# Two attention layers of a decoder block as one program on one core

**Profile.** How to read it: one execution, slowest core, us unless ns; L and a number is a source line. 1 busy time by engine, 2 the same in 40 slices (tenths; PEclk the granted TensorE clock), 3 DMA queues, 4 the chain that set the end, 5 groups by cost and what they waited for, 6 DMA issues and landing times. The chain is left out here.

```text
span 4625.9 us, 66773 instructions
## 1 busy us (share of the span) xinstructions
PE 4153.1 (90%) x21492; PEld 2421.7 (52%) x21492; DVE 2547.5 (55%) x4031; ACT 1699.0 (37%) x3116; POOL 1743.2 (38%) x1232
## 2 busy tenths in 40 slices
PE   5899899989999984899989998999999499999998
PEld 3443643454365423644554355436543377777776
DVE  2564455346545633477557655755674455555554
ACT  1354154425534540244335433442344222222222
POOL 2213222412232112276427633762473244444443
PEclk9999999989999997899999999999999699999998
DMA  2221222132223204322332143224220400000000
GB/s 86 63 63 48 79 67 64 49 92 51 51 79 79 59 24 152 77 42 56 114 101 49 49 146 83 42 61 143 67 48 9 148 22 29 33 28 29 28 28 12
DMA packets 136667, 294.91 MB, mean 64 GB/s; under 512 B 19888, under 2 KB 38192, under 8 KB 136304
## 3 DMA queue, kind: packets, MB, share of 16 engines
q1 hardware_dynamic: 125808, 273.07, 21.9%
q10 hardware_dynamic: 10496, 17.31, 1.0%
HBM read 145.87 MB, written 43.25 MB: 41 GB/s over the span
## 5 line engine op out<-in xcount | busy, mean ns | idle before, releaser
L1103 ACT ACTIVATE probs<-half 128x512 f32<-128x512 f32 x2048 | 1112.7, 595 | 1013.7 <-PE half L907 465.7
L904 PE MATMUL half<-stack 97*128 97x512 f32 x2048 | 876.5, 492 | 64.3 <-ACT probs L1103 28.7
L1334 DVE TENSOR_REDUCE mx<-wide 128x1 f32<-128x1024 f32 x512 | 601.9, 1220 | 554.2 <-PE wide L865 547.7
L1330 DVE CUSTOM_DVE_ANT_0 wide<-wide,mask_q 128x1024 f32<-128x1024 f32 x512 | 617.6, 1248 | 279.0 <-PE wide L865 261.7
L865 PE MATMUL wide<-stack 96*128 96x512 f32 x2048 | 652.8, 434 | 90.1 <-DVE mx L1330 39.4
L904 PEld LDWEIGHTS half<-stack 97*128 97x128 f32 x2048 | 374.7, 194 | 675.3 <-ACT probs L1103 318.0
L769 POOL TENSOR_TENSOR psums<-psums,probs 128x1024 f32<-128x1024 f32 x232 | 550.0, 2390 | 157.6 <-ACT probs L1103 138.3
L1720 PE MATMUL work_e<-w_in_e,x_e 128*128 128x512 f32 x2304 | 573.7, 401 | 19.1 <-DVEq L1976 11.3
L848 PE MATMUL acc<-probs,v 128*32 128x512 f32 x4096 | 552.3, 609 | 3.0 <-ACT u L1072 3.0
L865 PEld LDWEIGHTS wide<-stack 96*128 96x128 f32 x2048 | 389.2, 197 | 215.3 <-DVE mx L1330 66.6
L1720 PEld LDWEIGHTS work_e<-w_in_e,x_e 128*128 128x128 f32 x2304 | 429.8, 191 | 120.8 <-issue 20.8
(11 more groups left out here) (235 smaller groups left out, 4753.5 us busy)
## 6 DMA issues: line engine op xcount, KB each, us to landing
stack<-qk SPq DMA_DIRECT2D x336, 256.0 KB, 4.9
y<-x SPq DMA_DIRECT2D x8, 2048.0 KB, 8.7
x<-y SPq DMA_DIRECT2D x8, 2048.0 KB, 7.6
x_t<-xts ACTq DMA_DIRECT2D x16, 1024.0 KB, 6.0
mstage<-mask SPq DMA_DIRECT2D x32, 512.0 KB, 4.4
mstage<-mask_t SPq DMA_DIRECT2D x32, 512.0 KB, 4.1
stage<-x_t SPq DMA_DIRECT2D x24, 512.0 KB, 3.7
stack<-first SPq DMA_DIRECT2D x48, 256.0 KB, 5.0
```

The source lines that it names most:

```text
L904: last = pe.matmul(bank[:, :], stack[0:3 * DH + 1, s, 2 + h, kt * P:(kt + 1) * P], stack[0:3 * DH + 1, s, h, c * CH:(c + 1) * CH], start=T ...
L1103: act.activation(probs[:, kt % 2 * 2 + h, c * CH:(c + 1) * CH], bank[:, :], ACT.Exp, scale=SCALE).then_inc(free, 1)
L1330: dve.tensor_tensor_reduce(bank[:, :], bank[:, :], mask_q[:, t, :], 1.0, -3e38, ALU.add, ALU.max, mx[:, p % 3, n:n + 1]).then_inc(free, 1)
L1334: dve.tensor_reduce(mx[:, p % 3, n:n + 1], bank[:, :], AX.X, ALU.max).then_inc(free, 1)
```

**Starting point.**

| what | value |
|---|---|
| time, median of 3 runs | 4634.78 us (4632.2 to 4635.7) |
| the profiled execution's own time | 4627.98 us |
| its span | 4625.9 us, granted TensorE clock 0.952 |
| TensorE matmul (PE) busy | 4153.1 us, 90% |
| VectorE (DVE) busy | 2547.5 us, 55% |
| ScalarE (ACT) busy | 1699.0 us, 37% |
| GpSimd (POOL) busy | 1743.2 us, 38% |

**Reference program.**

```python
def attn(x):                                    # layer 1
    inner, outer, v = heads(x @ Wi), heads(x @ Wo), heads(x @ Wv)
    a = softmax(inner @ outer.T / sqrt(32)) * sigmoid(x @ Wa + ba)[q] * sigmoid(x @ We + be)[k]
    a = a / (a.sum(-1) + 1e-8)
    return turned(a @ v) @ Wout                 # a fixed rotation and scale of each head
def xattn(x, ctx, mask):                        # layer 2
    q, k, v = heads(x @ Wq.T + bq), heads(ctx @ Wk.T + bk), heads(ctx @ Wv.T + bv)
    s = where(mask == 0, -1e9, q @ k.T / sqrt(32))
    return softmax(s) @ v @ Wo.T + bo
x = layernorm(x + attn(x)); x = layernorm(x + xattn(x, ctx_1024, mask))
x = layernorm(x + expert_attention(x))          # layer 3: 16 experts, causal
```

**Patch.** Layer 1's call of `attention` keeps its arguments, and layer 2's call writes one program for both in five sections: the projections of layer 1's batch 0; a loop over three batches of layer 1; the pairs of layer 1's last batch with the projections of layer 2's batch 0; a loop over three batches of layer 2; the pairs of its last batch. The tiles of layer 1 that layer 2 doesn't use share the place of the masks. Of the 16 mask conversions at the turn, four stand in the last pair and the others behind V, output and K steps (`mask_places`). GpSimd sums V's eight row tiles (`vsum`), and `CS` multiplies the sum alone. In a round with three maxima they are put one by one between the score tiles, and the third behind `pv`. Layer 2's reciprocal is four pieces of 128 columns in place of two of 256, so `norm` has seven steps. The bias `bo` is added tile by tile, in the last batch in turn with the context tiles. All constants of both layers are loaded at the start. `expert_layer` only names its sections anew. The core of the diff:

```diff
             misc = due
-            due = []
             rate = MAXIMA[p][kt]
-            for n in range(rate):
-                m = ahead.pop(0)
-                if n == 2:
-                    continue
-                steps.append(m)
-                if m[2:] == (1, TT - 1):
-                    due.append(("mneg", m[1]))
-            late = [m] if rate == 3 else []
-            parts = block_parts(masked, *before) if before[0] >= 0 else ()
+            units_ = [ahead.pop(0) for n in range(rate)]
+            due = [("mneg", m[1]) for m in units_ if m[2:] == (1, TT - 1)]
+            parts = block_parts(att, *before) if before[0] >= 0 else ()
             if not rate:
                 steps += [("pv", *before, part) for part in parts[:1]]
                 parts = parts[1:]
-            steps += [("st", p, kt, 1, c) for c in range(NC_)]
-            steps += misc
-            for m in late:
-                steps.append(m)
-                if m[2:] == (1, TT - 1):
-                    due.append(("mneg", m[1]))
+            if rate == 3:
+                steps += [units_[0], ("st", p, kt, 1, 0), units_[1], ("st", p, kt, 1, 1)] + misc
+            else:
+                steps += units_ + [("st", p, kt, 1, c) for c in range(NC_)] + misc
+            late = units_[2:]
...
-            if not masked and nxt and p == 7 and kt in (5, 6):
+            if nxt == 0 and p == 7 and kt in (5, 6):
                 steps.append(("EX", kt - 5))
-            if masked and nxt and p == 7:
+            if nxt == 1 and p == 7 and kt < (TT if masked else HALF):
                 steps += [("mask", kt), ("mload", kt + 2)]
-            steps += [("pv", *before, part) for part in parts]
+            steps += [("pv", *before, part) for part in parts] + late
...
+def mask_places():
+
+    place = {("pv", n): n for n in range(4)}
+    place.update({("V", 3 + n): 4 + n for n in range(5)})
+    place.update({("out", 1 + 2 * n): 9 + n for n in range(4)})
+    place.update({("K", n): 13 + n for n in range(3)})
+    return place
+
+
+def section_steps(att, nxt):
 
     steps = []
     first = [("sm", 0, h, t) for h in range(2) for t in range(TT)]
+    change = att == 0 and nxt == 1
+    mask_at = mask_places()
+
+    def masks(kind, n):
+
+        if change and (kind, n) in mask_at:
+            m = mask_at[kind, n]
+            return [("mask", m)] + ([("mload", m + 2)] if m + 2 < 2 * TT else [])
+        return []
...
-        if masked and nxt:
-            steps.append(("bo",))
+    if att is not None:
+        if att == 1 and nxt is not None:
+            steps += [("bo", t) for t in range(TT)]
         steps += [("ct", t) for t in range(4)]
-        if masked and not nxt:
-            steps.append(("bo",))
+        if att == 1 and nxt is None:
+            steps += [("bo", 0), ("bo", 1)]
         for t in range(TT):
-            if nxt and t < 2:
+            if nxt is not None and t < 2:
                 steps += [("split", "wk", t), ("load", "wq", t)]
             steps.append(("out", t))
+            steps += masks("out", t)
             if t + 4 < TT:
                 steps.append(("ct", t + 4))
...
+            ks[0].append(("vsum",))
...
+    ios = (WAITING.pop(0), io)
+    plans = [Plan(number, att, nxt, loop, section_steps(att, nxt)) for number, (att, nxt, loop) in enumerate(
+        ((None, 0, False), (0, 0, True), (0, 1, False), (1, 1, True), (1, None, False)))]
...
+                    elif kind == "vsum":
+                        for t in (TT - 2, TT - 1):
+                            half_emptied(pool, sec, ("V", t))
+                            alone(pool)
+                        half_emptied(pool, sec, ("out", TT - 1))
+                        alone(pool)
+                        rows_ = lambda t: v[:, t, :, :].rearrange("p h d -> p (h d)")
+                        pool.tensor_tensor(vsum[:, :], rows_(0), rows_(1), ALU.add)
+                        for t in range(2, TT):
+                            pool.drain()
+                            pool.tensor_tensor(vsum[:, :], vsum[:, :], rows_(t), ALU.add)
+                        pool.drain().then_inc(pool_split, 1)
                     elif kind == "bo":
-                        pool.wait_ge(const_in, 16 * CONSTS)
-                        pool.wait_ge(res_in, residuals.upto(sec, ("res",)) * 16)
-                        alone(pool)
-                        for t in range(TT):
-                            pool.tensor_tensor(y[:, t, :], y[:, t, :], bo[:, :], ALU.add)
-                            pool.drain()
-                        pool.engine_nop().then_inc(bo_added, 1)
+                        t = step[1]
+                        if t == 0:
+                            pool.wait_ge(res_in, residuals.upto(sec, ("res",)) * 16)
+                            alone(pool)
+                        pool.tensor_tensor(y[:, t, :], y[:, t, :], bo[:, :], ALU.add)
+                        pool.drain().then_inc(bo_added, 1)
...
                     elif kind == "CS":
                         j = step[1]
+                        pe.wait_ge(pool_split, pool_splits.upto(sec, ("vsum",)))
                         for h in range(4):
-                            for t in range(TT):
-                                last = pe.matmul(bank[DH * h:DH * (h + 1), 0:1], v[:, t, 4 * j + h, :],
-                                                 ones[:, 0:1], start=(t == 0), stop=(t == TT - 1))
+                            a = DH * (4 * j + h)
+                            last = pe.matmul(bank[DH * h:DH * (h + 1), 0:1], vsum[:, a:a + DH], ones[:, 0:1],
+                                             start=True, stop=True)
...
-                        elif part < 3:
-                            some = u[:, 1, (part - 1) * CH // 2:part * CH // 2]
+                        elif part < 5:
+                            some = u[:, 1, (part - 1) * CH // 4:part * CH // 4]
                             dve.reciprocal(some, some)
                             dve.drain()
                         else:
-                            c = part - 3
+                            c = part - 5
                             a = 2 * DH * (p % 2)
...
                                   .then_inc(over_in[p % 2], 16)
 
-            run(Section(0, None, False, True, lists[0]))
+            run(Section(plans[0]))
             with sp.Fori(0, B - 1) as i:
-                run(Section(1, i, True, True, lists[1]))
-            run(Section(2, None, True, False, lists[2]))
-            sp.wait_ge(stored, 1 + B * 16)
+                run(Section(plans[1], i))
+            run(Section(plans[2]))
+            with sp.Fori(0, B - 1) as i:
```

More of the change, by code:

```diff
@@ L140, in section_steps @@
         steps += [("load", "xk", 2), ("load", "xk", 3), ("split", "xk", 2), ("split", "xk", 3)]
[L141 to L145, removed]
+        steps += [("turn_in",), ("EX", 0), ("EX", 1)]
     tail = [[] for _ in range(TT)]
-    if att:
-        tail[0] += [] if masked else [("sel", PAIRS - 1)]
-        for n in parts:
+    if att is not None:
+        tail[0] += [("sel", PAIRS - 1)] if att == 0 else []
+        for n in range(1 if att == 0 else 7):
             tail[n + 1].append(("norm", PAIRS - 1, n))
-    if nxt:
-        if not masked:
+    if nxt is not None:
+        if nxt == 0:
             steps += [("over_out",), ("AP",)]
[L154 to L157, removed]
+        if att is None:
+            for n in range(5):
+                tail[n].append(("turn", n))
+            tail[5].append(("turn_out",))
         for t in range(TT):
             steps.append(("V", t))
-            if masked:
+            if att == 1:
                 steps += [("mask", TT + t)] + ([("mload", TT + t + 2)] if t < TT - 2 else [])
-            steps += tail[t]
+            steps += masks("V", t) + tail[t]
         steps += [("load", "wk", 0), ("load", "wk", 1)]
@@ L217, in section_steps, with __init__ @@
         steps += [("xt", t) for t in range(TT)]
-    rows = list(steps)
-    if att and nxt:
+    if att == nxt:
         for kinds, name in ((WIDE_KINDS, "wpad"), (HALF_KINDS, "xpad")):
-            if sum(s[0] in kinds for s in rows) % 2:
-                rows.append((name,))
-    return rows
+            if sum(s[0] in kinds for s in steps) % 2:
+                steps.append((name,))
+    return steps
+class Plan:
+    def __init__(self, number, att, nxt, loop, steps):
+        self.number, self.att, self.nxt, self.loop, self.steps = number, att, nxt, loop, steps
@@ L226, with __init__ @@
 class Section:
-    def __init__(self, number, i, att, nxt, steps):
-        self.number, self.i, self.att, self.nxt, self.steps = number, i, att, nxt, steps
+    def __init__(self, plan, i=None):
+        self.number, self.att, self.nxt, self.loop, self.steps = plan.number, plan.att, plan.nxt, plan.loop, plan.steps
+        self.i = i
         one = lambda b: bass.ds(b, 1)
[L232 to L237, removed]
@@ L240 @@
-class Count:
-    def __init__(self, lists, test):
```

(156 more changed lines are left out.)

399 lines of the change are left out of this document (186 added, 213 removed).

**Estimate beforehand.** TensorE, busy 90% of the span, was taken to bound both attention layers. The terms 75 + 32 + 7 + 10 - 3 gave 121 us, so 4635 - 121 = 4514 us, between 4480 and 4548 us.

**After the run.** The edit saved 3.0% of the run time.

The changed kernel takes 4491.45 us (median of 4 runs, 4487.94 to 4496.87), the kernel before 4633.49 us (4 runs, 4625.6 to 4635.7). The ratio is 0.9697 with a 95% interval of 0.9683 to 0.9711. The two profiled spans differ by 4625.9 - 4491.5 = 134.4 us; the profiled execution of before was among its fastest.

What follows compares the result with a forecast made beforehand.

Steps and rivals of the forecast that it cites:

- The turn becomes an inner boundary: Between the two attention layers: the gap in score matmuls falls from 215 to 140 us, worth 75 us.
- V's sums cost 8 us at each of four boundaries: Batches of layer two: summing V on Pool first saves TensorE about 8 us per batch, 32 us for four.
- The row of maxima then sets the start of the scores: Layer two's batch boundary: row lands 5.0 us after its send, so scores start near 2377 us instead of 2384.8.
- The bias by tile returns 7 us in the last batch: Layer two's last output projection waits 8.6 us for Pool's bias; alternating bias and context tiles returns about 7 us.
- Maxima apart and quarters give 10 us: Rounds with three maxima: separated maxima and a reciprocal in quarters smooth them, 10 us over eight batches.
- The way to slower: Rounds with three maxima: VectorE's two banks hold TensorE 2.5 us in each of 80, losing 200 us; slower 0.04.
- More constants cost 3 us: Ahead of layer one: more constants and set-up lengthen the start by about 3 us.

**Why the prediction was right.**

The prediction was 4514 us, between 4480 and 4548; the kernel takes 4491.45 us. The direction held, and so did the mechanism of the two largest terms, the turn and V's sums; two smaller terms were read or placed wrongly. The gain was 142 us by the medians and 134.4 us by the two profiled spans, where 121 us were forecast.

The main cause is the joined program. With all other parts of the change and two programs the kernel took 4578.25 us, and joining them takes away the last 86.8 us of the 142. At the turn TensorE's idle time fell from 89.8 to 20.1 us, and the granted clock, the idle stretch included, rose from 0.76 to 0.96.

The terms below are read as stretches of the profiled executions: pairs run from the first to the last start of a batch's 256 score matmuls, boundaries and the turn from there to the next batch's first.

- **The turn becomes an inner boundary, 75 us.** Right, and a little small. The turn was 221.8 us and became 130.0 us, beside inner boundaries of 129.1 to 134.2 us. With two programs and every other part of the change it was 213.3 us, so the join took 83.3 us from it. Most of the difference to 75 us is a misread gap: I took it as 215 us from windows of 20 us, with the last score matmul near 1719 us, and that one starts at 1713.6 us. By the starts the same rule gives 221.8 - 141.7 = 80.1 us. With the loads and splits of the next layer and four mask conversions moved back behind the last pair, in one program, the turn took 170.4 us in place of 130.0, so loading ahead is about half of what the join brings. How much of the other 43 us is the stop itself, the unfilled tail of layer 1 or the clock was not separated; in the trace of before the second program issues its first load, of a constant, 10.6 us behind the last matmul of the first (1766.6 to 1777.2), and its first load of context 17.8 us behind it (at 1784.4).
- **V's sums cost 8 us at each of four boundaries, 32 us.** These are the column sums of V, 256 matmuls of one column, which Pool now prepares. Right. The three boundaries inside layer 2 went from 421.4 to 397.2 us and lost 24.2 us, and the turn lost 8.5 us to all parts but the join. With the sums alone put back on TensorE the kernel took 4533.35 us, 42 us more, 35 us of it in the four boundaries. The size is known to some us only, since the same three boundaries took 396.4 to 404.1 us over five kernels in which Pool sums behind the last output tile.
- **The row of maxima then sets the start of the scores, 5.0 us behind its send.** It held, 5.6 us, with 4.7 us of waiting on its transfer, but the price was borrowed. 5.0 us is what loads of 256 KB into the same tile take; the row itself, of 8 KB, lands in 1.8 us in the median of its 64 transfers. At this place it shares the DMA engines with six loads of 256 KB, and it took 3.3 us before and 4.8 us after. That 5.0 us came out is in part luck. The first two rows are of the kernel before, over its whole span, the third is of after, 2271 to 2279 us; the last number is the time to landing:

```profile
stack<-first SPq DMA_DIRECT2D x48, 256.0 KB, 5.0
stack<-mrow ACTq DMA_DIRECT2D x64, 8.0 KB, 1.8
```

```profile
stack_a<-mrow_a ACTq DMA_DIRECT2D x1, 8.0 KB, 4.8
```

- **The bias by tile returns 7 us in the last batch.** The effect is there, the reading was wrong, and no run has this part alone. From the last score matmul to the last matmul of the output projection before took 50.1 us and after 39.9 us. But the 8.6 us wait for Pool that I named was that for the first context tile, and it is still there at 9.0 us. The wait that went was the other one in the same row, 11.0 us on VectorE's `y` tile. VectorE in its turn stood idle 18.0 us until Pool had ended the eight bias sums (11.2 us, from 3597.8 to 3608.9 us); TensorE's wait is 1.8 us now. The end of the span lost only 3.8 us, since the expert layer, whose steps are the same, took 960.8 us in the profiled execution of after and 955.4 us in that of before (from its first matmul to the end). It took 958.0 to 961.3 us in the profiled executions of all six other kernels, so the odd one is before's, and that execution was 5.5 us faster than its median. Its reason stays open.
- **Maxima apart and quarters give 10 us.** The term that was mis-sized, and put on two causes where one acts. The eight stretches of pairs went from 2408.7 to 2388.0 us, 20.7 us less. With the old order of the maxima alone back (two in a row, the third ahead of the product with V) they took 26.6 us more and the kernel 4524.8 us, and with the reciprocal alone back in two pieces 0.7 us more and the kernel 4492.55 us. Over all six kernels with the new order they took 2388.0 to 2398.0 us, over the two with the old one 2408.7 and 2414.6 us: the order is worth about 20 us, the quarters nothing that shows.
- **The way to slower, VectorE's banks holding TensorE in the rounds with three maxima.** It did not come. TensorE's idle time ahead of the maxima tiles fell, in the pairs of layer 2's first batch from 5.1 to 0.1 us and in those of layer 1's first from 5.7 to 3.9 us.
- **More constants cost 3 us.** The start grew by 5.5 us; the first load of `x_t` is issued at 11.0 us where it was issued at 7.0 us.

Parts put back one at a time don't add up to the whole. The sums back on TensorE cost 42 us and the old order 33 us, 75 us together, but all parts other than the join bring only 55.2 us (4633.49 to 4578.25 us). Part of each is in stretches that its edit doesn't touch, 5.9 us of pairs in the one and 9.1 us of boundaries and turn in the other. The reason is open, and the shares of these two are known only roughly.

The group of after that stands for the last batch's output projection, 3450.3 to 3510 us, answers the earlier trace rows; after the bar stand busy time, mean ns, and then idle time with what ended it:

```profile
L831 PE MATMUL half_a<-w_a,ct_a 128*128 128x512 f32 x96 | 25.6, 421 | 11.2 <-POOLq L812 9.0 <-DVE y_a L1429 1.8
```

**What to carry to other kernels.**

Where two stages are written as two programs, compare the gap between them with a gap inside one: the difference is what joining them can bring, and about half of it (40 of 83 us at the turn) came here from loads and splits that start under the earlier stage. Of a row with two releasers ask of each what it waited for in its turn, since a change can take away one and leave the other. Work moved to Pool is free only where VectorE is not working beside it on what TensorE needs next: say by a wait when it may run.

**What the runs showed of the hardware.**

Pool and VectorE slow each other, by an amount that depends on VectorE's instruction. In the kernel with two programs whose Pool sums V beside VectorE's output tiles, VectorE's layer norm of two tiles, two instructions, took 2.75 us where 0.97 to 1.00 us is usual, a `scalar_tensor_tensor` on three SBUF operands 1.75 us in place of 0.74 us (Pool idle), and a sum of a PSUM bank and an SBUF tile its usual 0.69 us. One of Pool's sums took 1.67 us in place of a median of 1.27 us. The three boundaries inside layer 2 took 421.2 us so and 401.7 us with Pool's sums held until the last output tile was computed: the overlap undid 19.5 us of what the sums on Pool had gained.

The Trainium skill, "SBUF — State Buffer", section "SBUF: two separate sides", says that VectorE and GpSimd hold a shared pair of ports in turn, each for a whole instruction, when VectorE's has two SBUF inputs or runs in a mode that uses both ports. The trace agrees: the two kinds that grew read SBUF alone, and grew by about 1 us an instruction, less than one of Pool's sums (1.27 us), as a wait for the rest of one would; the one that reads PSUM did not grow. That the layer norm's instruction runs in such a mode no run shows.
